# Layer-0 attention of a two-layer decoder: another order of the turns, the projection and the mix

### What does this kernel compute?

```python
# per batch entry: S = 128 rows, 16 heads of 8
q, k, v = rope(x @ Wq), rope(x @ Wk), x @ Wv
# compressed: 8 blocks of 16 keys; selected: the 2 best blocks, 8 entries each
a_win = _masked_softmax(sw, wmask[None, None])          # window branch
out_win = jnp.einsum('bhst,bhtd->bhsd', a_win, v4).transpose(0, 2, 1, 3).reshape(b, s, DOUT)
g = jax.nn.softmax(x @ Wg + bg, axis=-1)
out = g[..., 0:1] * out_comp + g[..., 1:2] * out_sel + g[..., 2:3] * out_win
return out @ Wo + bo
x = _layernorm(x + _L0_attn_ref(...), axis=-1)
```

### Which lines change?

On TensorE, the turn of the next x goes in front of the turned scores, the next projection in front of the pick, the mix directly behind the pick, the turn of the small scores behind the mix, and the turn of the output behind the turns of q and k. On ScalarE the copies are put in the matching order.

```diff
@@ TensorE body
                 importance(b)
+                if not last:
+                    turn_x(b + 1)
                 score_turned(b)
                 if not last:
-                    turn_x(b + 1)
+                    project(b + 1)
                 pick(b)
-                if not last:
-                    project(b + 1)
+                mix(b)
                 if not first:
                     turn_small(b - 1)
-                mix(b)
-                if not first:
-                    turn_o(b - 1)
                 if not last:
                     turn_q(b + 1)
                     turn_k(b + 1)
+                if not first:
+                    turn_o(b - 1)
                 score_small(b)
@@ ScalarE body
                 q2_out(b)
-                exps(b, 0)
                 if not last:
                     xT_out(b + 1)
+                exps(b, 0)
                 exps(b, 1)
+                oT_out(b)
                 if not first:
                     smallT_out(b - 1)
-                oT_out(b)
                 if not last:
                     new_values(b + 1)
                     gate_exp(b + 1)
+                    qT_out(b + 1)
+                    kT_out(b + 1)
                 if not first:
                     o_out(b - 1)
-                if not last:
-                    qT_out(b + 1)
-                    kT_out(b + 1)
                 small_exp(b)
```

### What does the profiler show before the change?

One profiled execution on the slowest core, in us unless ns is written; L12 is line 12 of the kernel. 1 busy time (PEld: TensorE's weight loads), 2 busy tenths in 40 slices (PEclk: granted clock), 3 DMA queues, 4 the chain that ended last, 5 costly groups with the idle time before them and its releaser, 6 DMA issues. The chain is left out here.

```text
span 2345.0 us, 73078 instructions
## 1 busy us (share of the span) xinstructions
PE 2029.9 (87%) x30126; PEld 1507.2 (64%) x30126; DVE 1383.1 (59%) x3999; ACT 872.8 (37%) x1578; POOL 605.0 (26%) x1190
## 2 busy tenths in 40 slices
PE   2888888887999999778589999999789875999967
PEld 1666666665888888656467777777677762554435
DVE  1777776774566667623756666666454544666536
ACT  0433333333444444311034444444354442544422
POOL 1333323332112222301401111111222225555421
PEclk9999999998999999878889999999898986999989
DMA  6000000001000000022400000000000000000000
GB/s 243 1 0 0 0 0 0 0 0 46 2 4 8 5 6 4 9 59 80 130 1 0 0 0 0 0 0 0 2 0 0 0 1 1 0 0 0 0 1 36
DMA packets 30683, 37.52 MB, mean 16 GB/s; under 512 B 9195, under 2 KB 22164, under 8 KB 30088
## 3 DMA queue, kind: packets, MB, share of 16 engines
q1 hardware_dynamic: 28552, 32.35, 4.1%
q0 software_dynamic: 2048, 4.00, 0.6%
HBM read 27.10 MB, written 9.44 MB: 16 GB/s over the span
## 5 line engine op out<-in xcount | busy, mean ns | idle before, releaser
L1071 DVE RECIPROCAL x_rden<-x_den 128x256 f32<-128x256 f32 x64 | 112.2, 1753 | 62.5 <-ACT x_den L1018 60.2
L1712 DVE RECIPROCAL t_rden<-t_den 128x256 f32<-128x256 f32 x64 | 111.9, 1749 | 54.0 <-ACT t_den L1674 54.0
L1513 POOL TENSOR_TENSOR t_rstd<-t_mv,g_consts 128x1 f32<-128x1 f32 x32 | 33.6, 1048 | 399.8 <-DVE t_mv L1727 399.8
L2180 DVE TENSOR_REDUCE f_q_pad<-f_rows_ps 128x16 f32<-128x2048 f32 x32 | 73.4, 2293 | 76.1 <-PE f_rows_ps L1962 76.1
L1883 POOL TENSOR_TENSOR f_gain<-f_gain,g_consts 128x20 f32<-128x20 f32 x32 | 114.1, 3566 | 2.5
L2086 ACT ACTIVATE f_probs<-f_cols_ps 128x1024 f32<-128x1024 f32 x64 | 62.0, 1021 | 82.4 <-PE f_cols_ps L1980 82.4
L520 ACT ACTIVATE a_probs<-a_wide_ps 128x1024 f32<-128x1024 f32 x64 | 66.0, 1033 | 62.7 <-PE a_wide_ps L378 62.7
L2086 ACT ACTIVATE x_probs<-x_cols_ps 77x1024 f32<-77x1024 f32 x64 | 61.8, 1014 | 55.3 <-PE x_cols_ps L1985 55.3
L1667 ACT ACTIVATE t_w_a<-t_score_ps 128x1024 f32<-128x1024 f32 x64 | 65.5, 1023 | 40.5 <-PE t_score_ps L1574 38.8
L1705 DVE SCALAR_TENSOR_TENSOR t_w_a<-t_w_a,g_consts 128x1024 f32<-128x1024 f32 x64 | 77.1, 1204 | 2.2 <-ACT t_w_b L1668 2.2
L2180 DVE TENSOR_REDUCE x_q_pad<-x_rows_ps 128x16 f32<-128x1232 f32 x32 | 46.2, 1443 | 42.3 <-PE x_rows_ps L1962 42.3
(11 more groups left out here) (434 smaller groups left out, 5654.1 us busy)
## 6 DMA issues: line engine op xcount, KB each, us to landing
g_m_w<-in_m_w SPq DMA_DIRECT2D x2, 2048.0 KB, 17.6
expert_slots<-x_zero SPq DMA_DIRECT2D x8, 320.0 KB
m_tok<-expert_slots SPq DMA_DIRECT2D x8, 320.0 KB, 3.2
expert_results<-m_res SPq DMA_DIRECT2D x8, 320.0 KB, 2.8
g_x<-in_x SPq DMA_DIRECT2D x4, 512.0 KB, 5.6
m_fc_mix<-in_f_fc_mix SPq DMA_DIRECT2D x8, 256.0 KB
m_pj_mix<-in_f_pj_mix SPq DMA_DIRECT2D x8, 256.0 KB
m_pj_s<-in_f_pj_s SPq DMA_DIRECT2D x8, 256.0 KB
```

Source lines behind the costliest of these rows:

```text
L1071: dve.reciprocal(rden[:, PAIR * u:PAIR * (u + 1), :], den[:, PAIR * u:PAIR * (u + 1), :]).then_inc(inverted[u], 1)
L1712: dve.reciprocal(rden[:, PAIR * h:PAIR * (h + 1), :], den[:, PAIR * h:PAIR * (h + 1), :]).then_inc(inverted[h], 1)
L2180: dve.tensor_reduce(q_pad[:, par, :, :, HD].rearrange("p c l -> p l c"), rows_ps[:, :, 0:GROUPS * KEYS].rearrange("p l (c k) -> p l c k", ...
```

### How long did it take before?

| | |
|---|---|
| median of 3 runs | 2346.97 us (2344.57 to 2349.32) |
| profiled execution, its own time | 2346.77 us |
| its span | 2345.0 us |
| TensorE busy | 2029.9 us, 87% |
| VectorE busy | 1383.1 us, 59% |
| ScalarE busy | 872.8 us, 37% |
| GpSimd busy | 605.0 us, 26% |
| TensorE busy in the stretch 220 to 320 us (layer-0 attention) | 87.23 of 100 us |
| granted TensorE clock there | 0.94 |

### Did it help?

Change in run time: -0.84%.

| | before | after |
|---|---|---|
| median | 2346.97 us (2339.08 to 2350.2, 5 runs) | 2324.88 us (2322.0 to 2333.32, 5 runs) |
| profiled execution, its own time | 2346.77 us | 2322.0 us |
| its span | 2345.0 us | 2320.2 us |
| full-clock iteration of the loop | 15.04 us | 14.70 us |
| stretches of the loop at half clock | 15 | 7 |

The ratio is 0.9916, with a 95% interval of 0.9889 to 0.9943: faster by 0.8%, against a forecast of 0.25%.

What follows compares the result with a forecast made beforehand. The prediction took TensorE, not always fed, as what everything in the layer-0 attention loop waits on; 0.2 us saved in each of some 30 iterations, 6 us, took 2346.97 us to a forecast 2341 us, range 2334 to 2348.

Steps and rivals of the forecast that it cites:

- The projection fills the gap in front of the pick, and the mix the one in front of the small turns: Layer-0 attention loop, TensorE: projection (0.82 us) moves into the 0.54 us wait, mix into the 0.67 us wait.
- The turn of q starts 1.0 us earlier, held by ScalarE's copies: Loop, TensorE: turn of q starts near 215.8 instead of 216.77, with about 0.9 us of new idling before it.
- The later output turn takes back 0.8 us of that: Loop, TensorE: output turn, now behind the turns, takes back about 0.8 us of the 1.0 us.
- a gain of 0.2 us per iteration: Loop: small scores, VectorE's reductions and next scores come about 0.2 us earlier in some 30 iterations, 6 us.
- The failed step: Loop sum: 0.2 us in each of some 30 iterations, 6 us, with no gain from TensorE's clock counted.
- a loss on the other side: Loop: new values only at 216.0, 0.1 us lost per iteration and some lost clock, about 2352 us; slower: chance 0.12.

### Why was the prediction right about the direction and wrong about the size?

The main cause of the measured 22 us is two terms of about equal size. The reordered iteration is 0.345 us shorter at full clock (15.04 to 14.695 us, 10.7 us over 31 iterations), and TensorE's clock falls to 1.2 GHz in 7 stretches of the loop instead of 15, which returns 9.9 us. Both are read from the two profiled executions, whose loops differ by 20.6 us; 4.2 us more of their difference lie in unchanged code and are chance as far as is known. The second was shown by itself: with the old order and TensorE's two idle gaps merely filled by products that nothing reads, the iteration at full clock stayed at 15.04 us, the slow stretches fell from 15 to 6, and the kernel took 2331.63 us against 2344.49.

- **The projection fills the gap in front of the pick, and the mix the one in front of the small turns: right.** Both waits (0.54 and 0.67 us in the mean) vanished, and the mix ran within 0.1 us of the forecast place.
- **The turn of q starts 1.0 us earlier, held by ScalarE's copies: right.** It started 1.04 us earlier, with 0.84 us of idling in front of it (0.9 forecast).
- **The later output turn takes back 0.8 us of that: too much.** It took back 0.68 us. Its price was read off the 0.87 us between the mix's end and the turn of q in the kernel before, but 0.1 us of those were a wait of the turn of q for the new values. With 1.04 in place of 1.0, a gain of 0.2 us per iteration became 0.35, and 6 us became 10.7. By itself this miss would have left the time inside the range: 2347 less 10.7 is 2336 us, and the range began at 2334.
- **The failed step: the clock was taken as unchanged, and named only as a loss on the other side.** The sum went by durations at full clock and put the clock at nothing. But the profile before showed a clock of 0.94 between 220 and 320 us: 20.8 us of the loop were lost to 15 stretches at 1.2 GHz, and 8 of them began in or right behind the idle gap in front of the small turns. There the mix at half clock cost 1.94 us in place of 1.08. A change that closes this gap had to be credited with 8 stretches of 1.4 us, 11 us; 9.9 came. This is why the measured time lay 9 us under the range.
- **The moves were taken together, and they do depend on one another.** The projection's move alone made the gap in front of the small turns 1.22 us long, left the full-clock iteration at 15.05 us, raised the slow stretches to 19 and measured 2349.73 us: no gain. Everything but the projection's move measured 2322.18 us against the same 2344.49, as good as the whole change, with an iteration of 14.96 us and 2 slow stretches in its trace. So the mix in front of the small turns (with the later output turn, from which it wasn't separated) carries the change; the projection's move on top of it shortens the iteration by 0.26 us at full clock, which the clock loss (10.9 against 3.1 us in the traced executions) takes back.
- **The output turn's move was forecast as a cost, and is at least no gain.** With it put back in front of the turn of q the kernel measured 2315.36 us against 2344.49, a ratio of 0.9883 where the whole change had 0.9916, and 14.64 us per iteration. The intervals of the two ratios overlap, so a gain from putting it back isn't shown.

What is open: why two kernels with the same 0.74 us wait for the row maxima and almost the same iteration (14.70 and 14.96 us) have 7 and 2 slow stretches. Each count is of one traced execution, though the granted clock of all their executions agrees with it (median 0.947 and 0.953 over the whole run). The stretches don't come at random: in the changed kernel they begin at 156.2, 231.3, 262.0, 337.1, 367.8, 442.9 and 473.6 us, 75.1 and 30.7 us apart by turns. So the iteration's length may decide how many gaps end in a slow stretch; that was not tried. If so, part of the clock term can be luck: another order with the same gaps may get more or fewer of them.

### What carries over to other kernels?

Where the granted clock of a stretch is under 1.0, look up at which wait each slow stretch begins, and count closing that wait twice: once for the chain, where it may be worth nothing, and once for the clock. Idle time on TensorE can cost more than its own length, as the work behind it may run at half clock, and gathering two short waits into one long one gained nothing here (2349.73 us against 2344.49). Before a reordering is judged by its parts, see into which gap each part sends the idle time: here the move that only filled the first gap was worth nothing, as the wait grew by as much in the next.

### What did the runs show of the hardware?

- Idle gaps of well under a microsecond were enough for the clock to fall. In this loop slow stretches began in, or within 1 us behind, waits of 0.67, 0.74 and 1.22 us (one of 1.0 us in an early iteration), and each was about 3.4 us long (some twice that). The Trainium skill, TensorE: Matmul & The Clock Gate, section "A second HAM failure mode: psum-queue depth-cycling", tells of a kernel whose short idles between groups of matmuls are frequent enough that the clock oscillates between its two levels; the traces here agree, with 15 such stretches in one loop.
- Not every gap does it: none began at the 0.58 us in front of the pick (0.54 in the mean), nor at the 0.84 us in front of the turn of q, though the latter is longer than the 0.67 us that did. The runs don't say why.
- Added work can pay. Two unread 128x128 products per iteration, put into the 0.74 us wait for the row maxima, took away all 7 remaining slow stretches of the changed kernel and 11.1 us of its traced loop. It measured 2311.88 us against 2339.42 for the kernel before on the same chip, ratio 0.9879 (0.9848 to 0.9909), where the changed kernel had 0.9916 (0.9889 to 0.9943).
